# Two attention layers in one program block: the second layer's preparation beside the first layer's last projection

**Trace summary.** How to read it: one execution, slowest core, us unless ns; L and a number is a source line. 1 busy time by engine, 2 the same in 40 slices (tenths; PEclk the granted TensorE clock), 3 DMA queues, 4 the chain that set the end, 5 groups by cost and what they waited for, 6 DMA issues and landing times. The chain is left out here.

```text
span 2669.1 us, 39417 instructions
## 1 busy us (share of the span) xinstructions
PE 2603.2 (98%) x13824; PEld 1819.5 (68%) x13824; DVE 1810.5 (68%) x2577; ACT 945.6 (35%) x1163; POOL 1071.5 (40%) x453
## 2 busy tenths in 40 slices
PE   6999999999999999999999999999979999999998
PEld 5665765765576567557666765765568888888887
DVE  5688479658847975885698478558864665556555
ACT  2343144234414422441353154134342342234322
POOL 0496079229806940990496089239700000000000
PEclk9999999999999999999999999999989999999999
DMA  3662554265345525533663554265333122322232
GB/s 131 185 151 79 171 139 108 87 206 130 99 138 159 131 88 185 125 92 116 177 147 91 174 138 101 91 206 123 103 124 107 63 82 67 106 71 75 75 97 79
DMA packets 149787, 321.29 MB, mean 120 GB/s; under 512 B 23056, under 2 KB 23696, under 8 KB 149648
## 3 DMA queue, kind: packets, MB, share of 16 engines
q1 hardware_dynamic: 147088, 319.18, 41.9%
q10 hardware_dynamic: 2560, 0.26, 0.1%
HBM read 178.60 MB, written 100.66 MB: 105 GB/s over the span
## 5 line engine op out<-in xcount | busy, mean ns | idle before, releaser
L277 POOL TENSOR_TENSOR acc<-acc,pt 128x1024 f32<-128x1024 f32 x384 | 913.3, 2378 | 30.1
L459 DVE TENSOR_REDUCE half_max<-ps 128x1 f32<-128x512 f32 x1024 | 656.2, 686 | 145.7 <-PE ps L594 145.7
L307 ACT ACTIVATE pt<-ps 128x1024 f32<-128x1024 f32 x512 | 523.3, 1027 | 359.3 <-PE ps L603 359.3
L277 POOL TENSOR_TENSOR acc<-pt 128x1024 f32<-128x1024 f32 x64 | 153.5, 2399 | 806.9 <-ACT pt L307 806.9
L594 PE MATMUL ps<-k_hi_rows,q_hi_rows 64*128 64x512 f32 x1024 | 446.1, 467 | 6.6 <-DVE half_max L459 6.5
L644 PE MATMUL ps<-pt,v_sb 128*64 128x512 f32 x2048 | 451.1, 593 | 0.0
L644 PEld LDWEIGHTS ps<-pt,v_sb 128*64 128x64 f32 x2048 | 145.7, 137 | 289.1 <-issue 267.9
L575 PE MATMUL ps<-ho,wqkv_hi 128*128 128x512 f32 x1024 | 323.3, 397 | 0.0
L603 PE MATMUL ps<-q_hi_rows,k_hi_rows 64*128 64x512 f32 x1024 | 314.9, 437 | 4.9 <-ACT pt L307 4.9
L594 PEld LDWEIGHTS ps<-k_hi_rows,q_hi_rows 64*128 64x128 f32 x1024 | 175.8, 183 | 169.0 <-DVE half_max L459 66.8
L603 PE MATMUL ps<-q_lo_rows,k_hi_rows 64*128 64x512 f32 x1024 | 271.3, 392 | 0.0
(11 more groups left out here) (110 smaller groups left out, 3760.1 us busy)
## 6 DMA issues: line engine op xcount, KB each, us to landing
k_hi_rows<-k_hi_scratch SPq DMA_DIRECT2D x128, 256.0 KB, 4.8
k_lo_rows<-k_lo_scratch SPq DMA_DIRECT2D x128, 256.0 KB, 4.4
ho<-o_stage SPq DMA_DIRECT2D x128, 256.0 KB, 3.7
xb<-x SPq DMA_DIRECT2D x36, 512.0 KB, 5.8
x_res<-x_scratch SPq DMA_DIRECT2D x66, 256.0 KB, 3.0
q_hi_scratch<-pt SPq DMA_DIRECT2D x64, 256.0 KB, 2.6
q_lo_scratch<-pt SPq DMA_DIRECT2D x64, 256.0 KB, 3.0
k_hi_scratch<-pt SPq DMA_DIRECT2D x64, 256.0 KB, 2.1
```

Source lines behind the costliest of these rows:

```text
L277: nc.gpsimd.tensor_tensor(sums, pt[:, 0, :] if j == 1 else sums, pt[:, j, :], ALU.add).then_inc(acc_done, 1)
L307: nc.scalar.activation(pt[:, t, :], ps[:, bank:bank + 2, :].rearrange("p a n -> p (a n)"), ACT.Exp).then_inc(exp_done, 1)
L459: nc.vector.tensor_reduce(half_max[:, c * QT // 2 + t, half:half + 1], ps[:, c, :], AX_X, ALU.max, negate=True).then_inc(max_done, 1)
```

**Old kernel.**

| what | value |
|---|---|
| time, median of 3 runs | 2675.06 us |
| profiled execution | 2670.92 us, span 2669.1 us |
| PE busy | 2603.2 us, 98% of the span |
| DVE busy | 1810.5 us, 68% |
| ACT busy | 945.6 us, 35% |
| POOL busy | 1071.5 us, 40% |
| mean granted TensorE clock | 0.996 |

**Task.**

```python
# layer 0: group norm, attention with 8 heads of 64, projection, residual
h = group_norm(x, gn_scale, gn_bias)                       # 32 groups
q, k, v = split(einsum('oc,bcn->bon', qkv_w, h) + qkv_b)
attn = softmax(einsum('bhcn,bhcm->bhnm', q / sqrt(64), k))
out = einsum('bhnm,bhcm->bhcn', attn, v)
x = x + einsum('oc,bcn->bon', proj_w, out) + proj_b
# layer 1: attention with one head, q and k of 64 channels, v of 512
q = einsum('dc,bcn->bnd', Wq, x) + bq
k = einsum('dc,bcn->bdn', Wk, x) + bk
atten = softmax(einsum('bnd,bdm->bnm', q, k))
v = einsum('dc,bcn->bdn', Wv, x) + bv
x = einsum('bcj,bij->bci', v, atten) * gamma + x
```

**Change tried.** Both layers' instructions stand in one block: each engine runs its part of layer 0 and then its part of layer 1. Layer 1's tiles are allotted from the start of the memory again, over those of layer 0, in an order that puts what is needed early over tiles that are read no more; PSUM is one tensor for both. The last batch of layer 0 is written out behind a loop over seven, on SyncE, ScalarE and VectorE; it leaves out the normalisation, splits and loads of an unused next input. In it, SyncE issues the loads of layer 1 in two parts, around the move of the last head's output; ScalarE and VectorE split weights and the first input, and VectorE does so ahead of the eight drains of the projection. The first input passes through the two slots of `x_sb`, so tiles 2 and 3 wait for the splits of tiles 0 and 1. New waits order the layers: TensorE's `values` on all eight drains, VectorE's second layer on all stores of the last batch. The diff without changes of indentation:

```diff
@@ layer0, sync
-with sp.Fori(0, B) as b:
+def batch(b, last):
...
-        if h == 0:
+        if h == 0 and not last:
             sp.wait_ge(h_lo_done, h_count)
-        if h < KC:
-            load_x((b + 1) % B, h)
+        if h < KC and not last:
+            load_x(b + 1, h)
     sp.wait_ge(pv_ready, b * HEADS + HEADS)
     sp.wait_ge(acc_done, b * HEADS * ADDS + HEADS * ADDS)
     sp.dma_start(res..., x_tiles(b)).then_inc(xr_in, 16)
+    if last:
+        prepare(sp, 0)
     move_out(b, HEADS - 1, b * HEADS + HEADS)
+    if last:
+        prepare(sp, 1)
     for j in range(PJ_ITEMS):
         sp.wait_ge(pj_done, b * PJ_ITEMS + j + 1)
         sp.dma_start(x1_dram[...], res[:, j, :]).then_inc(tiles_free, 16)
+with sp.Fori(0, B - 1) as b:
+    batch(b, False)
+batch(B - 1, True)
 sp.wait_ge(tiles_free, 16 + B * PJ_ITEMS * 16)
@@ layer0, scalar
     output_hi(b, HEADS - 1)
+    if last:
+        prepare(act)
+        return
     for k in range(KC):
...
@@ layer0, vector
-        else:
+        elif not last:
             for part in range(2):
                 norm_chain(b_next, part)
-        if 2 <= h < 2 + KC:
+        if 2 <= h < 2 + KC and not last:
...
-    for part in range(2, 5):
-        norm_chain(b_next, part)
+    if not last:
+        for part in range(2, 5):
+            norm_chain(b_next, part)
     output(b, HEADS - 1)
-    for k in range(KC):
-        norm_apply(b_next, k)
-    for k in range(KC - 1):
-        split_lo(b + 1, k)
+    if last:
+        prepare(dve)
+    else:
+        for k in range(KC):
+            norm_apply(b_next, k)
+        for k in range(KC - 1):
+            split_lo(b + 1, k)
     dve.wait_ge(xr_in, b * 16 + 16)
     for j in range(4):
         project_out(b, j)
-    split_lo(b + 1, KC - 1)
+    if not last:
+        split_lo(b + 1, KC - 1)
     for j in range(4, PJ_ITEMS):
         project_out(b, j)
@@ layer1
-sp.dma_start(raw_qk, w_qk...).then_inc(wqk_in, 16)
-for k in range(KC):
-    sp.dma_start(first_x[:, k, :], x1_dram[0, k * P:(k + 1) * P, :]).then_inc(first_x_in[k], 16)
...
+def prepare_sync(sp, part):
+    if part == 0:
+        sp.dma_start(raw_qk[:], w_qk...).then_inc(wqk_in, 16)
+        for k in range(2):
+            load_x(sp, 0, k)
+        sp.dma_start(raw_v[:], w_v...).then_inc(wv_in, 16)
+    else:
+        for k in range(2, KC):
+            sp.wait_ge(x_lo_done, k - 1)
+            load_x(sp, 0, k)
...
+        for j in range(2):
+            load_res(sp, 0, j)
+
+def prepare_scalar(act):
+    act.wait_ge(shared.pv_ready, B * HEADS)
+    act.wait_ge(wqk_in, 16)
+    nc.scalar.activation(wqk[0][:], raw_qk[:], ACT.Copy).then_inc(w_hi_done, 1)
+    for k in range(KC):
+        split_hi(act, 0, k)
+    act.wait_ge(wv_in, 16)
+    for k in range(KC):
+        nc.scalar.activation(wv[0][:, k, :], raw_v[:, k, :], ACT.Copy).then_inc(w_hi_done, 1)
+
+def prepare_vector(dve):
+    dve.wait_ge(w_hi_done, 1)
+    nc.vector.tensor_tensor(wqk[1][:], raw_qk[:], wqk[0][:]..., ALU.subtract).then_inc(setup_done, 1)
+    for k in range(KC):
+        split_lo(dve, 0, k)
+    for k in range(KC):
+        dve.wait_ge(w_hi_done, 2 + k)
+        nc.vector.tensor_tensor(wv[1][:, k, :], raw_v[:, k, :], wv[0][:, k, :]..., ALU.subtract).then_inc(setup_done, 1)
@@ layer1, vector
+dve.wait_ge(shared.tiles_free, 16 + B * PJ_ITEMS * 16)
 dve.wait_ge(consts_in, 64)
@@ layer1, tensor
 pe.wait_ge(setup_done, 1)
 with pe.Fori(0, B) as b:
     for half in range(HALVES):
         queries_keys(b, half)
     pe.wait_ge(setup_done, 1 + KC)
+    pe.wait_ge(shared.pj_done, B * PJ_ITEMS)
     values(b, 0)
@@ build
-layer0(nc, ...)
-layer1(nc, x1, ...)
+with nc.Block() as block:      
...
+    def _(dve):
+        vector0(dve, prepare_vector)
+        vector1(dve)
...
```

More of the change, by code:

```diff
@@ L16 @@
+from collections import namedtuple
 from contextlib import ExitStack
@@ L716, in layer1, with sb, sem @@
-def layer1(nc, x1_dram, w_qk, w_v, b_qk, b_v, gamma, eye, out):
+    tile_stack = ExitStack()
+    def sb(name, shape, dt=F32):
+        return tile_stack.enter_context(nc.sbuf_tensor(name, shape, dt))
+    def sem(name):
+        return ctx.enter_context(nc.semaphore(name))
+    ps = ctx.enter_context(nc.psum_tensor("ps0", [P, 8, BANK], F32))
+    wq = [sb(f"wqkv_{p}", [P, KC, 3 * C], F32R) for p in ("hi", "lo")]
+    wp = [sb(f"wproj_{p}", [P, KC, C], F32R) for p in ("hi", "lo")]
+    ho_parts = sb("ho", [P, 2, KC, N], F32R)
@@ new lines, in layer0 @@
+    ho = [ho_parts[:, part] for part in range(2)]
+    q_hi = sb("q_hi_rows", [P, SLOTS, BANK], F32R)
+    k_hi = sb("k_hi_rows", [P, SLOTS, N], F32R)
+    q_lo = sb("q_lo_rows", [P, 2, BANK], F32R)
+    k_lo = sb("k_lo_rows", [P, 2, N], F32R)
+    q_sh = sb("q_sh", [P, 2, BANK], F32R)
+    one_row = sb("one_row", [P, P], F32R)
+    v_sb = sb("v_sb", [P, KT, C])
+    pt = sb("pt", [P, KT, N])
+    acc = sb("acc", [P, 2, N])
+    xb = sb("xb", [P, KC, N])
+    o_stage = sb("o_stage", [P, 2, BANK], F32R)
@@ new lines, in layer0 @@
+    r_bc = sb("r_bc", [P, BANK])
+    ones = sb("ones", [P, HD])
+    half_max = sb("half_max", [P, QT, 2])
+    shift = sb("shift", [P, 32], F32R)
+    shift_t = sb("shift_t", [P, 32])
+    bv_row = sb("bv_row", [P, C])
+    par = sb("par", [P, 8 + 3 * KC])
+    bn6 = sb("bn6", [P, KC, 2, 6])
+    st = sb("st", [P, 64])
+    stt = sb("stt", [P, 64])
+    sq = sb("sq", [P, 32])
+    gs = sb("gs", [P, 10])
+    gn = sb("gn", [P, 64])
+    tile_stack.close()
+    bqk_sb, scale_sb, bias_sb, bproj_sb = par[:, 0:8], par[:, 8:12], par[:, 12:16], par[:, 16:20]
@@ new lines, in layer0 @@
+    consts_in = sem("consts_in")
+    w_in = [sem(f"w_in_{i}") for i in range(4)]
+    x_in = [sem(f"x_in_{k}") for k in range(KC)]
+    w_hi_done = sem("w_hi_done")
+    w_lo_done = sem("w_lo_done")
+    wv_lo_done = sem("wv_lo_done")
+    setup_done = sem("setup_done")
+    gn_chain = sem("gn_chain")
+    gn_done = sem("gn_done")
+    h_hi_done = sem("h_hi_done")
+    h_lo_done = sem("h_lo_done")
+    qkv_ready = sem("qkv_ready")
+    qk_hi_done = sem("qk_hi_done")
+    qk_lo_done = sem("qk_lo_done")
@@ new lines, in layer0 @@
+    v_done = sem("v_done")
+    qk_stored = [sem(f"qk_stored_{i}") for i in range(STAGES)]
+    qk_loaded = [sem(f"qk_loaded_{i}") for i in range(SLOTS)]
+    lo_loaded = [sem(f"lo_loaded_{i}") for i in range(2)]
+    s_ready = sem("s_ready")
+    max_done = sem("max_done")
+    shift_done = sem("shift_done")
+    shift_ready = sem("shift_ready")
+    shift_in = [sem(f"shift_in_{i}") for i in range(2)]
+    st_ready = sem("st_ready")
+    exp_done = sem("exp_done")
+    acc_done = sem("acc_done")
@@ new lines, in layer0 @@
+    sum_ready = sem("sum_ready")
+    inv_done = sem("inv_done")
+    pv_ready = sem("pv_ready")
+    o_scaled = sem("o_scaled")
+    o_hi_done = sem("o_hi_done")
+    o_done = sem("o_done")
+    o_moved = sem("o_moved")
+    xr_in = sem("xr_in")
+    pj_read = sem("pj_read")
+    pj_ready = sem("pj_ready")
+    pj_done = sem("pj_done")
+    tiles_free = sem("tiles_free")
+    raw = pt[:].rearrange("p k n -> p (k n)")
+    w_raw = [raw[:, i * KC * C:(i + 1) * KC * C].rearrange("p (k o) -> p k o", k=KC) for i in range(4)]
@@ new lines, in layer0, with x_tiles, split_cols @@
+    w_parts = [[wq[part][:, :, i * C:(i + 1) * C] for i in range(3)] + [wp[part][:]] for part in range(2)]
+    res = raw[:, 0:KC * N].rearrange("p (j n) -> p j n", n=BANK)
+    qk_stage = [raw[:, (4 + 2 * part) * N:(6 + 2 * part) * N].rearrange("p (a n) -> p a n", a=STAGES) for part in range(2)]
+    def x_tiles(b):
+        return x[b].rearrange("(k p) n -> p k n", p=P)
+    def split_cols(k):
+        return [slice(0, BANK), slice(BANK, N)] if k == KC - 1 else [slice(0, N)]
+    SPLITS = KC + 1
@@ new lines, in gpsimd @@
+    def gpsimd(pool):
+        pool.wait_ge(w_hi_done, 1)
+        nc.gpsimd.tensor_tensor(w_parts[1][2], w_raw[2], w_parts[0][2].bitcast(F32), ALU.subtract).then_inc(wv_lo_done, 1)
+        with pool.Fori(0, B) as b:
+            for h in range(HEADS):
+                sums = acc[:, h % 2, :]
+                for j in range(1, KT):
+                    if j == 1 and h >= 2:
+                        pool.wait_ge(sum_ready, b * HEADS + h - 1)
+                    pool.wait_ge(exp_done, b * HEADS * KT + h * KT + j + 1)
+                    if j > 1:
+                        pool.wait_ge(acc_done, b * HEADS * ADDS + h * ADDS + j - 1)
+                    nc.gpsimd.tensor_tensor(sums, pt[:, 0, :] if j == 1 else sums, pt[:, j, :], ALU.add).then_inc(acc_done, 1)
@@ new lines, in scalar, with weights_hi, qk_hi, exp @@
+    def scalar(act, prepare):
+        def weights_hi(i):
+            act.wait_ge(w_in[i], 16)
+            nc.scalar.activation(w_parts[0][i], w_raw[i], ACT.Copy, scale=HD ** -0.5 if i == 0 else 1.0
+                                 ).then_inc(w_hi_done, 1)
+        def qk_hi(b, i):
+            tile = i // 2
+            col = (tile % 2) * 4 + tile // 2
```

(351 more changed lines are left out.)

1415 lines of the change are left out of this document (495 added, 920 removed).

**Effect.** New time over old: 0.9964, so close to no change.

The changed kernel takes 2664.5 us, the median of 8 runs (2663.01 to 2668.49), against 2673.64 us for the kernel before, also the median of 8 (2671.4 to 2678.07). The ratio is 0.9964, with a 95% interval of 0.9954 to 0.9975: faster by 9.1 us.

A forecast was written before the change was run, and what follows sets the result against it. TensorE was taken to bound the kernel nearly throughout, except at the join between the layers. A restart 6.5 us earlier and a microsecond for ready v weights gave 2675.06 - 7.5 = 2667.5 us, range 2661 to 2672.5.

The forecast's parts named there:

- a clear gain: Whole kernel: faster was given a chance of 0.70, within 0.2% 0.25, slower 0.05.
- What was at stake: Join between the layers: 14.85 us of TensorE idle and 4.5 us of clock, of which only part is won.
- 4.5 us of half clock: Second layer's first 24 products: 10.0 us where a later batch needs 5.46; most of the 4.5 expected lost again.
- 6.5 by an earlier restart: Behind the first layer's last projection: VectorE's drains free TensorE at about 1952.5, not 1959.04, 6.5 us earlier.
- 1 because the v weights are ready: Behind the second layer's first 24 products: a microsecond comes back, since the v weights are ready.
- The projection's delay: First layer's last projection: the last head's move lands about 1941 behind 2.4 MB of loads; projection ends 2 to 3 us later.
- What sets the restart: VectorE at the join: splits end about 1950, only then four drains, 2.72 us together, free TensorE at about 1952.5.
- The third and fourth input tiles: Second layer's input loads: they wait for split tiles and land about 1943 and 1945; last split ends about 1947.
- The way to slower: VectorE's preparation ahead of drains: at half the rate for 3.9 MB, drains end after 1961, time about 2678; slower 0.05.

**Why the prediction was right.**

**The outcome.** Forecast were 2667.5 us in a range of 2661 to 2672.5 and a clear gain; measured were 2664.5 against 2673.64, faster by 9.1 us. The main cause is that the second layer's loads and splits ran beside the first layer's last projection. With the same single block and the same dropped work, but the preparation put behind the drains (VectorE's eight reads of the projection out of PSUM), the kernel took 2671.8 us (ratio to before 0.9991, interval 0.9982 to 1.0000); with the unused work of the last batch dropped and nothing else changed it took 2671.9 us (0.9996, 0.9987 to 1.0005). Neither can be told from no change. The overlap's part is not an earlier restart: counted from the issue of the last head's move, TensorE began the second layer's products 27.17 us later before, 22.26 us later in the changed kernel, and 21.45 and 22.78 us later in the two kernels without the overlap. Its part is that these products don't wait: the first 24, for q and k, took 7.29 us, against 14.62 and 10.89 in those two and 9.99 before.

**What was at stake.** The forecast saw 14.85 us of TensorE's idle and 4.5 us of half clock at the join and took 7.5 as won: 6.5 by an earlier restart, 1 because the v weights are ready, nothing by the clock. In the traces, the stretch from the issue of the last head's move to layer 1's second batch fell from 118.27 to 110.33 us, by 7.94: 4.9 by the restart, 0.9 by the v weights, 1.65 by the clock and 0.5 by a wait that the forecast didn't have. So the total came out partly by luck: the restart gave 1.6 us less than forecast, the clock and that wait 2.2 more.

**The projection's delay was mis-sized.** The last head's move was expected to queue behind 2.4 MB of loads and delay the projection's end by 2 to 3 us. It took 10.0 us to land instead of 3.4, TensorE waited 5.44 us for it, and part of the projection's last quarter ran at half clock: counted from the move's issue, the projection ended about 7 us later than before. As the forecast had it, this cost nothing at the restart: with the move issued first, the projection ended 7.15 us sooner and TensorE still restarted 1.47 us later, 23.73 instead of 22.26 us behind the move's issue. The move in that run landed in 3.6 us, so the queue behind the loads was its delay. The Trainium skill ("DMA: Bandwidth & Descriptors", section "Queues, rings and completion order") says that each DMA engine consumes a queue's descriptors in ring order; this trace agrees, with 10.0 us against 3.6.

**What sets the restart was right, its time was 1.6 us too early.** VectorE's order, all splits and then the drains, was named as the limit, and TensorE's wait for the drains shows it (2.78 us). Counted from the move's issue, TensorE was expected to restart 20.6 us later (1952.5 less 1931.9); it took 22.26, against 27.17 before: 4.9 us won instead of 6.5. The third and fourth input tiles, expected 11.1 and 13.1 us behind the move's issue, were there for their splits after 13.4 and 14.7; the chain that ended last holds 8.35 us from the issue of the third tile's load to the start of its split.

**The clock gave back more than forecast, but not 2.7 us.** Most of the 4.5 us that the first 24 products lose was expected to be lost again, as half clock. That reading of the kernel before was too large: its 9.99 us hold 0.52 us of wait for the second input tile and 0.53 us for the v weights, so against the 5.46 us of a later batch half clock cost 3.5 us. After the change the 24 took 7.29 us without a wait, so half clock still cost 1.8 and 1.65 us came back. The forecast had put TensorE's idle time in one piece of 5 to 6 us; it came as 5.44 and 2.78 with the projection's last 24 products between, and the granted clock was 0.66 in 1945 to 1950, 1.00 in 1950 to 1955 and 0.66 in 1955 to 1960, where before it stood at 0.50 from 1950 to 1965. The Trainium skill ("TensorE: Matmul & The Clock Gate", section "Part 1: The HAM clock gate") says that the throttled state is the default and activity releases it; the traces agree as far as they go, with 0.50 after the idle and 1.00 after the products.

The split of the idle time explains little of it: with the move first, TensorE idled 11.40 us in one piece and the 24 products took 7.91 us, only 0.62 more. What goes with the clock better is whether the inputs were there. In the three kernels where the 24 products waited for inputs, half clock cost 3.5 us (before, 14.85 us of idle ahead of them), 3.8 (the unused work dropped, 10.45) and 4.35 (the preparation behind the drains, 9.12); with all inputs there it cost 2.45 behind 11.40 us of idle. That the waits among the products put off the clock's return is argued from these traces; no run changed only that.

**The microsecond for the v weights came.** Ready v weights were to give back about 1 us. The wait of 0.53 us for their split is gone, and the 36 products behind the first 24 took 8.16 us instead of 8.50: 0.87 in all.

**The way to slower did not open.** Loads at half of 340 GB/s would have put the drains behind 1961 us. The stretch from 1940 to 1945 moved 267 GB/s with the DMA engines full, and the drains began at 1953.38.

**A term that the forecast did not have.** The splits and normalisation of an unused input also left the last batch. The forecast put the whole earlier restart down to the preparation beside the projection, and that step failed: the dropped work alone let TensorE restart 4.4 us earlier, against 4.9 in the changed kernel. But then the first 24 products took 10.89 us, with a wait of 1.63 us for the second input tile, and the stretch became 3.7 us shorter, against 7.94 with the overlap. What the overlap adds is that inputs and weights are all there when TensorE restarts, and that its clock is back sooner. The overlap with the unused work kept was not run.

**What stays open.** The join's 7.94 us less a loss of 1.2 us in the last batch (told in the last section) make 6.7 us by single traces; the medians give 9.1, with an interval of 6.7 to 12.3 (0.25% to 0.46% of 2673.64). The traces lie at its edge, and the rest isn't explained.

**What to carry to other kernels.**

Where one stage hands over to the next, count TensorE's restart and then the first products behind it: nearly the same restart (4.4 and 4.9 us earlier) was worth 3.7 us with inputs still arriving and 7.9 with all of them in place, and the earliest restart of all (5.7 us) only 1.4, because TensorE then waited 4.8 us among the first products. Issue loads for the next stage early even if they delay a transfer that the current one needs, as long as another engine's chain sets the handover; find out which by asking what the first product waits for. And drop work for an iteration that doesn't come, but don't expect the time to fall by its length.

**What the runs showed of the hardware that was not expected.**

The last batch, written out behind a loop, ran slower though it had less to do. From the first to the sixth head's output, VectorE's reciprocals of the kernel before and of the one that only dropped the unused work:

```profile
1805.28 3.36 DVE L471 RECIPROCAL r_bc<-ps 128x512 f32<-128x512 f32 x1 [0.32 <-PE ps L633]
...
1896.90 3.36 DVE L471 RECIPROCAL r_bc<-ps 128x512 f32<-128x512 f32 x1 [0.35 <-PE ps L633]
```

```profile
1804.26 3.36 DVE L485 RECIPROCAL r_bc<-ps 128x512 f32<-128x512 f32 x1 [0.35 <-PE ps L654]
...
1896.69 3.36 DVE L485 RECIPROCAL r_bc<-ps 128x512 f32<-128x512 f32 x1 [0.34 <-PE ps L654]
```

That is 91.62 us before and 92.43 with the work dropped; the changed kernel took 92.44 and the two others 92.42 and 92.41. Over the whole last batch the four lost 1.2 us each. In that stretch VectorE was busy 77.4 us instead of 81.7 and the DMA moved 106 GB/s instead of 124, so neither was fuller. All four kernels have both the batch written out and the work dropped; what the loss comes from was not tried.
